# Merging the two score visits of narrow units in the causal attentions that shift by a row maximum

### What does this kernel compute?

```python
def attention(x, c_attn_w, c_proj_w):
    b, t, c = x.shape
    hd = c // H
    q, k, v = jnp.split(x @ c_attn_w, 3, axis=-1)
    q = q.reshape(b, t, H, hd).transpose(0, 2, 1, 3)
    ...
    att = jnp.einsum('bhqd,bhkd->bhqk', q, k) / jnp.sqrt(jnp.asarray(hd, x.dtype))
    causal = jnp.tril(jnp.ones((t, t), bool))
    att = jnp.where(causal, att, jnp.asarray(-jnp.inf, att.dtype))
    att = jax.nn.softmax(att, axis=-1)
    y = jnp.einsum('bhqk,bhkd->bhqd', att, v)
    y = y.transpose(0, 2, 1, 3).reshape(b, t, c)
    return y @ c_proj_w
```

### Which lines change?

`narrow` no longer excludes the attentions with a row maximum, so that units of at most 256 queries become one visit of four heads there too: TensorE writes all four heads' scores at the place of the first visit, and ScalarE takes one exponential (L796) where it took two (L800). The mask goes onto the first 128 columns of each head's own part of the bank.

```diff
     def narrow(U):
 
 
-        return not use_max and HALF - units[U % nu][2] <= HALF // 2
+        return HALF - units[U % nu][2] <= HALF // 2
...
                     if masks:
-                        m = pe.matmul(PS[:, bank, c0:c1], S.ident_b[:], S.tri_k[:, 0:c1 - c0], start=False,
+                        m = pe.matmul(PS[:, bank, to.start:to.start + c1 - c0], S.ident_b[:], S.tri_k[:, 0:c1 - c0], start=False,
                                       stop=True, skip_group_check=True)
```

### What does the profiler show before the change?

How to read it: one execution, slowest core, us unless ns; L and a number is a source line. 1 busy time by engine, 2 the same in 40 slices (tenths; PEclk the granted TensorE clock), 3 DMA queues, 4 the chain that set the end, 5 groups by cost and what they waited for, 6 DMA issues and landing times. The chain is left out here.

```text
span 2526.9 us, 37079 instructions
## 1 busy us (share of the span) xinstructions
PE 2125.5 (84%) x13732; PEld 1255.0 (50%) x13732; DVE 1603.7 (63%) x3493; ACT 1423.1 (56%) x2088; POOL 780.6 (31%) x426
## 2 busy tenths in 40 slices
PE   4999999999999926678718786999989738999798
PEld 2666666666666523522315443444447523444467
DVE  5887787787877456631265646877433677777224
ACT  3777777777877552379661342566643253666541
POOL 3787786776867301142101203100000022000000
PEclk8999999999999957789858896899989866999899
DMA  2000000000000050152040302211010012110100
GB/s 74 1 5 1 3 5 1 1 3 5 1 3 1 1 171 1 43 133 51 28 144 1 93 24 58 70 39 39 2 34 1 1 31 77 40 39 20 34 1 18
DMA packets 43909, 82.11 MB, mean 32 GB/s; under 512 B 8962, under 2 KB 17810, under 8 KB 40722
## 3 DMA queue, kind: packets, MB, share of 16 engines
q1 hardware_dynamic: 43730, 79.74, 11.4%
HBM read 64.09 MB, written 14.88 MB: 31 GB/s over the span
## 5 line engine op out<-in xcount | busy, mean ns | idle before, releaser
L800 ACT ACTIVATE probs<-psum_banks 128x1024 f32<-128x1024 f32 (+3 forms) x544 | 442.6, 864 | 297.7 <-PE psum_banks L670 235.5
L1231 POOL TENSOR_SCALAR l0a_rows<-l0a_rows,l0a_rinv 128x1024 f32<-128x1024 f32 x160 | 454.6, 2846 | 188.0 <-DVE l0a_rinv L1193 184.2
L879 DVE TENSOR_REDUCE neg_max<-psum_banks 128x1 f32<-128x512 f32 (+3 forms) x672 | 406.1, 659 | 162.3 <-PE psum_banks L702 100.3
L1181 DVE TENSOR_REDUCE l0a_nmax<-psum_banks 128x1 f32<-128x1024 f32 x256 | 312.5, 1221 | 139.7 <-PE psum_banks L1075 137.9
L666 PE MATMUL psum_banks<-q_stack,k_stack 75*128 75x512 bf16 (+7 forms) x1216 | 283.9, 339 | 52.2 <-ACT probs L800 25.6
L1127 ACT ACTIVATE l0a_rows<-psum_banks,l0a_nmax 128x1024 f32<-128x1024 f32 x256 | 286.0, 1117 | 60.6 <-DVE l0a_nmax L1181 59.3
L698 PE MATMUL psum_banks<-k_stack,q_stack 72*128 72x128 bf16 (+3 forms) x1024 | 249.8, 325 | 47.9 <-DMA q_stack<-q_parts 42.4
L1089 PE MATMUL psum_banks<-packed,l0a_rows 128*128 128x128 f32 x2048 | 267.1, 273 | 2.0 <-POOL l0a_rows L1231 0.9
L1074 PE MATMUL psum_banks<-l0a_kh,l0a_qw 128*128 128x512 f32 x512 | 242.6, 474 | 21.6 <-POOL l0a_qw L1220 13.7
L1089 PEld LDWEIGHTS psum_banks<-packed,l0a_rows 128*128 128x128 f32 x2048 | 239.1, 141 | 42.4 <-issue 4.8
L686 PE MATMUL psum_banks<-probs,v_ones 128*32 128x512 f32 (+3 forms) x2432 | 240.3, 506 | 9.7 <-ACT o_sum L771 6.5
(11 more groups left out here) (289 smaller groups left out, 3423.4 us busy)
## 6 DMA issues: line engine op xcount, KB each, us to landing
q_stack<-q_parts SPq DMA_DIRECT2D x24, 576.0 KB
k_stack<-k_parts SPq DMA_DIRECT2D x48, 192.0 KB
qkv<-in_l0f_w SPq DMA_DIRECT2D x6, 1024.0 KB, 5.5
moe_b<-in_l0f_b SPq DMA_DIRECT2D x32, 128.0 KB, 3.7
k_stack<-k_eight SPq DMA_DIRECT2D x16, 256.0 KB
l1f_w<-in_l1f_w SPq DMA_DIRECT2D x16, 256.0 KB, 4.9
q_stack<-q_parts SPq DMA_DIRECT2D x32, 96.0 KB
q_parts<-parts SPq DMA_DIRECT2D x12, 256.0 KB
```

The lines of the kernel that those rows point to most:

```text
L800: act.activation(S.Pt[:, U % PBUFS, 2 * half:2 * half + 2, c0:HALF], PS[:, bank:bank + 2, c0:HALF], ACT.Exp).then_inc(exp_done, 1)
L879: dve.tensor_reduce(out, scores, AX, ALU.max, negate=True).then_inc(job_read, 1)
L1181: dve.tensor_reduce(R.nmax4[:, s % 4:s % 4 + 1], scores(s), AX, ALU.max, negate=True).then_inc(max_done, 1)
L1231: rows_divided.mark(pool.tensor_scalar(R.Pr[:, s % RING, :], R.Pr[:, s % RING, :], R.rinv4[:, s % 4:s % 4 + 1], None, ALU.mult))
```

### What were the times without the change?

| | us |
|---|---|
| median of 3 runs | 2525.82 |
| lowest, highest | 2520.69, 2530.26 |
| profiled execution, its own time | 2528.58 |
| its span in the profile | 2526.9 |
| TensorE busy | 2125.5 (84%) |
| VectorE busy | 1603.7 (63%) |
| ScalarE busy | 1423.1 (56%) |
| GpSimd busy | 780.6 (31%) |

### Did it help?

Run time stayed within half a per cent, down by 0.46%.

The changed kernel takes 2511.67 us (median of 5 runs, 2508.44 to 2520.47); the kernel before took 2525.82 us beside it (5 runs, 2517.53 to 2530.26). The ratio over all these runs is 0.9954, with a 95% interval of 0.9939 to 0.9969, so the change saves about 11.6 us (7.8 to 15.4; the two medians alone differ by 14.2). Timed a second time, the ratio was 0.9958 (0.9944 to 0.9972). The profiled execution of the changed kernel took 2509.64 us, with a span of 2507.9 us.

The account below looks back on a forecast made before the run. TensorE, busy 167.03 of 170 us, was taken to bound the attentions; at most 0.7 us in the last group plus 1 us of weight-load waits gave about 1.5 us an attention, 3 us of 2525.8: 2523 us, within 2512 to 2533.

Parts of the forecast that it names:

- the 3 us that the sum gave: Both 16-head causal attentions of the last blocks: about 1.5 us saved in each, 3 us of 2525.8.
- The change moves no column of matmul work, only ahead of the values and side jobs: TensorE in both attentions: same four products and four masks, no longer split around values and side jobs; no gain counted.
- The last group, sized at 0.7 us for shorter exponentials: Each attention's last group, without row maxima, ScalarE busy 21.88 of 30 us: four merged units save at most 0.7 us.
- TensorE's weight load waits for an exponential, 1 us can be saved: TensorE's 37 weight-load waits for exponentials, 17.2 us, largely hidden behind a running product: an estimated 1 us can be saved.
- ScalarE's 5.5 us an attention only lengthen its idle time: Merged exponentials save ScalarE 5.5 us per attention, mostly adding idle time, since it already waits 57.1 us for masked scores.
- The way to the other side: Row-maximum jobs back to back stall TensorE on VectorE: about 2542 us; chance of slower 0.10.
- the step's 0.3 us for each merged unit: Slower case: TensorE stalling on VectorE costs 0.3 us more in each of 64 merged units, giving about 2542 us.

### Why was the prediction right in its direction and short in its size?

The forecast was 2523 us within 2512 to 2533, with a chance of 0.75 that the time stays within 0.5%. The ratio of 0.9954 lies only just inside that half per cent (its interval, 0.9939 to 0.9969, reaches beyond), the median of 2511.67 us lies 0.3 us below the range, and the gain of some 11 us is about four times the 3 us that the sum gave. The main cause is that TensorE writes all four heads' scores of a narrow unit ahead of the values without waiting for the second half of the unit before. In the first pair of profiles the two attentions are 4.6 and 5.3 us shorter, 9.9 of the 11.6 us: 0.40 us in each group that has row maxima to compute (31.51 to 31.11 us), and about 2 us at the end of each attention, from its last row-maximum product on (35.1 and 35.0 us before, 33.0 and 33.1 us after). The second attention's 5.3 us stand beside a granted clock of 0.81 before and 0.83 after over its first 60 us, so that some tenths of them may not be the change's.

- **"The change moves no column of matmul work, only ahead of the values and side jobs": right, but it was taken to be free, and this step failed.** TensorE was busy for 98% of the stretch, yet not evenly held: across the narrow units it waits for VectorE's row maxima, and behind the values VectorE waits for TensorE. Two products and two masks, moved from the second place to the first, cut VectorE's wait from 0.99 to 0.76 us in one half of a group and from 1.17 to 0.99 us in the other, and a group from 31.51 to 31.11 us. With the merged bank places and one exponential kept, but the scores split around the values as before, the waits were 1.00 and 1.17 us and a group 31.52 us again.
- **The last group, sized at 0.7 us for shorter exponentials, gave 2.1 and 1.9 us at the end of each attention.** The term was sized by the wrong cause. With the exponential split in two again, everything else as changed, the end took 33.1 and 33.4 us against 33.0, and the whole kernel 0.9965 of before. With the old wait for the preceding exponential put back ahead of heads 2 and 3, where it holds up the values too, it took 37.4 us, and the whole kernel 1.0007 of before. What counts is the wait for the banks.
- **"TensorE's weight load waits for an exponential, 1 us can be saved": the right wait, but in the wrong place.** In the groups with row maxima, 1590 to 1800 us, it went from 13.0 to 12.3 us only; at the end, 1800 to 1840 us, from 11.9 to 8.7 us.
- **ScalarE's 5.5 us an attention only lengthen its idle time: right.** Two exponentials in place of one cost at most 0.4 us at the end. The Trainium skill, page "Perfetto Trace Analysis", section "Optimizing Scalar/DVE Operations", says that grouping into larger operations can improve throughput if the engine is saturated; the trace agrees from the other side, with ScalarE busy for 105.57 of 170 us and next to nothing gained by the grouping.
- **The way to the other side, that TensorE stalls on VectorE when the row-maximum jobs run back to back: its waits did grow, the time did not.** Weight loads of these jobs waited 13.8 us before and 20.8 us after (1590 to 1800 us). Yet from the values ahead of a group's narrow units to those behind them it was 5.12 us before and after in one half of the group, and 5.48 and 5.53 us in the other: the step's 0.3 us for each merged unit did not come.

Neither part does it alone. The order without the room (two visits as before, written back to back) made a group 31.32 us, since the second visit now stood for 0.36 us ahead of the values until its banks came free, made the end 35.9 us, and the kernel 1.0014 of before. The room without the order (four heads in one pair of banks, but the last two written behind the values) made the end 33.7 us but left the group at 31.52; the kernel was at 1.0023, with lower granted clocks beside it (0.78 over the first 60 us of both attentions). The Trainium skill, page "Perfetto Trace Analysis", section "Optimization Strategy" under "Identifying Performance Opportunities", says that the same gap repeating on an engine that should be saturated can mean too little PSUM for the next tile; the trace agrees at the ends, where TensorE's products waited 8 times for exponentials that free banks (4.2 us in 1800 to 1840 us), once for 0.51 us at the second visit of a unit of 256 queries.

What stays open is the rest. The two first profiles differ by 9.1 us outside the attentions, mostly because the granted clock in the expert blocks behind them was 0.88 and 0.87 over 40 us before and 1.00 after (0.12 and 0.13 of 40 us are some 10 us, an estimate). Before, it was 0.88 twice again in a second profile; with the change it was 0.99 and 0.89 in a second one. Whether the change makes that dip rarer was not settled; 9.9 us in the attentions against 11.6 us (7.8 to 15.4) and 10.6 us (7.1 to 14.1) in the timed runs need no such effect. The clock moves the attentions too: in the second profiles they took 263.4 and 265.8 us before and 264.0 and 259.8 us with the change, where the clock over the first 60 us was 0.83 and 0.78 before, and 0.73 and 0.81 with it. The period of a group and the time of the end came out there as in the first profiles, and the gain is read from them.

### What carries over to other kernels?

An engine that is busy for 98% of a stretch can still gain from the order of its work: find where it waits for another engine and where that one waits for it, and move work from the second place to the first. Small tiles that share a bank let the writer run one tile further ahead, which counts where it waits for a bank; check that it also issues them early enough, since here neither part alone made the kernel faster. When a change merges instructions and also moves a wait, split the two by an experiment before crediting the merging: here the merged instruction gave next to nothing.

### What did the runs show of the hardware?

The granted clock of TensorE can fall to its lower level (1.2 GHz) for some microseconds in a stretch that looks the same to the profile: in the expert blocks behind the attentions TensorE was busy for 39.21 of 40 us, at a mean clock of 1.00 in one execution and 0.87 in another. Behind the first attention of the kernel before, the clock rose from 0.51 (1854.8 to 1862.8 us, TensorE busy for 5.44 of 8 us) to 1.00 (1870.8 to 1878.8 us, busy throughout), and fell to 0.50 from 1880.8 to 1884.8 us though TensorE stayed busy. The part from the second attention's end to the end of the span took 147.4 and 147.3 us in the two profiles without that dip, and 152.1 to 153.6 us in the six with it, so that a single pair of profiles can differ by 5 us or so in a stage that was not touched. The period of a repeated group at full clock was free of this: in each of the kernels its distances came out alike within 0.03 us in both attentions.
